# Decoder attention units: probability and next-row transposes taken in turn by halves

### What is the reference?

```python
def attention(Q, K, V, causal):
    d_k = Q.shape[-1]
    scores = jnp.einsum('bqd,bkd->bqk', Q, K) / jnp.sqrt(jnp.asarray(d_k, Q.dtype))
    if causal:
        mask = jnp.tril(jnp.ones((q_len, k_len), dtype=bool))
        scores = jnp.where(mask[None], scores, -jnp.inf)
    w = jax.nn.softmax(scores, axis=-1)
    return jnp.einsum('bqk,bkd->bqd', w, V)
sa = attention(y, y, y, causal=True)
y = layernorm(y + sa, g1, beta1)
ca = attention(y, Z, Z, causal=False)
y = layernorm(y + ca, g2, beta2)
h = jax.nn.relu(jnp.einsum('bsd,df->bsf', y, w1) + b1)
ff = jnp.einsum('bsf,fd->bsd', h, w2) + b2
y = layernorm(y + ff, g3, beta3)
```

### Which lines change?

On TensorE, units 0 to 7 now go by halves: probabilities of half 0, rows of unit n + 1 half 0, probabilities of half 1, rows of unit n + 1 half 1. On ScalarE the copy of the probabilities of half 1 moves behind both copies of the next rows. No instruction is added or removed apart from waits that repeat. The wait for dres_done thereby stands ahead of the probabilities of half 1.

```diff
-        def pe_unit_transposed(pe, n):
+        def pe_unit_transposed(pe, n, halves=range(U)):
             stage = n // UNITS
             at_least(pe, s("dres_done"), n - 1)
...
-            for v in range(U):
+            for v in halves:
                 pe.wait_ge(s("dy_ready"), U * n + v + 1)
...
-        def pe_unit_probs(pe, n):
+        def pe_unit_probs(pe, n, halves=range(U)):
...
-            for v in range(U):
+            for v in halves:
...
                 if n < 2 * UNITS:
-                    pe_unit_probs(pe, n)
+                    for v in range(U):
+                        pe_unit_probs(pe, n, (v,))
+                        pe_unit_transposed(pe, n + 1, (v,))
...
-                if n < LAST_UNIT:
+                if 2 * UNITS <= n < LAST_UNIT:
                     pe_unit_transposed(pe, n + 1)
...
                     act_unit_exp(act, n)
-                    for v in range(U):
-                        act_unit_probs(act, n, v)
+                    act_unit_probs(act, n, 0)
                     act_unit_transposed(act, n + 1)
+                    act_unit_probs(act, n, 1)
```

### Where does the old version spend its time?

One profiled execution on the slowest core, in us unless ns is written; L12 is line 12 of the kernel. 1 busy time (PEld: TensorE's weight loads), 2 busy tenths in 40 slices (PEclk: granted clock), 3 DMA queues, 4 the chain that ended last, 5 costly groups with the idle time before them and its releaser, 6 DMA issues. The chain is left out here.

```text
span 672.8 us, 14327 instructions
## 1 busy us (share of the span) xinstructions
PE 541.7 (81%) x3822; PEld 424.5 (63%) x3822; DVE 413.1 (61%) x1813; ACT 347.2 (52%) x1154; POOL 350.8 (52%) x590
## 2 busy tenths in 40 slices
PE   2978889889898998888978899828889951887990
PEld 1756667677776777676756677616776751666770
DVE  3565756666576566756547777458875657572333
ACT  2646556565665656564634566515674300455770
POOL 6343445646475565645536777613313256367661
PEclk9999999999999999999888999957999975688996
DMA  8009910097101001030021233060000001222315
GB/s 273 27 1 286 380 49 5 14 328 249 28 6 36 1 13 29 9 149 4 15 53 41 86 105 89 25 203 6 28 1 1 1 33 36 57 76 83 97 33 187
DMA packets 44166, 52.89 MB, mean 79 GB/s; under 512 B 5507, under 2 KB 28310, under 8 KB 43962
## 3 DMA queue, kind: packets, MB, share of 16 engines
q1 hardware_dynamic: 30266, 29.99, 14.7%
q10 hardware_dynamic: 9120, 12.99, 5.5%
q0 software_dynamic: 4704, 9.00, 3.9%
HBM read 24.35 MB, written 28.52 MB: 79 GB/s over the span
## 5 line engine op out<-in xcount | busy, mean ns | idle before, releaser
L670 POOL TENSOR_SCALAR ARENA<-ARENA,RCP 128x128 f32<-128x128 f32 (+1 forms) x256 | 107.8, 437 | 138.6 <-DVE RCP L635 138.6
L524 ACT ACTIVATE ARENA<-ARENA,NEGM 128x128 f32<-128x128 f32 (+1 forms) x256 | 114.1, 447 | 124.2 <-DVE NEGM L613 124.2
L613 DVE CUSTOM_DVE_ANT_0 ARENA<-bank,MB 128x128 f32<-128x128 f32 (+1 forms) x256 | 75.8, 351 | 14.5 <-PE bank L347 13.2
L324 PE MATMUL bank<-SPLITS 128*128 128x256 f32 x384 | 63.9, 303 | 12.8 <-DVE SPLITS L578 11.9
L726 POOL TENSOR_TENSOR RSTD<-MV,HALF 128x4 f32<-128x4 f32 (+1 forms) x32 | 31.2, 976 | 81.2 <-DVE MV L720 81.1
L324 PEld LDWEIGHTS bank<-SPLITS 128*128 128x128 f32 x384 | 50.5, 193 | 33.5 <-issue 18.6
L635 DVE RECIPROCAL RCP<-RSUM 128x4 f32<-128x4 f32 x64 | 11.4, 178 | 91.1 <-ACT ARENA L524 90.2
L531 DVE COPY ARENA<-bank 128x384 f32<-128x384 f32 x128 | 63.4, 537 | 3.3 <-PE bank L357 3.3
L347 PE MATMUL bank<-ARENA 64*128 64x128 f32 (+1 forms) x512 | 60.0, 353 | 6.2 <-ACT ARENA L475 6.1
L376 PE MATMUL bank<-ARENA 128*64 128x256 f32 (+1 forms) x512 | 56.5, 341 | 8.0 <-DVE ARENA L531 6.7
L357 PE MATMUL bank<-ident,ARENA 128*128 128x128 f32 x384 | 56.0, 282 | 1.6 <-POOL ARENA L670 0.9
(11 more groups left out here) (279 smaller groups left out, 1258.9 us busy)
## 6 DMA issues: line engine op xcount, KB each, us to landing
slots<-WT ACTq DMA_DIRECT2D x1, 8840.0 KB, 27.4
slots<-WT SPq DMA_DIRECT2D x1, 8320.0 KB, 31.0
RAW<-slots SPq DMA_DIRECT2D x39, 65.0 KB, 1.8
OWN<-slots SPq DMA_DIRECT2D x39, 65.0 KB, 1.9
W1RAW<-in_L_ffn_W SPq DMA_DIRECT2D x8, 256.0 KB
OWN<-in_L_ffn_b SPq DMA_DIRECT2D x1, 2048.0 KB, 7.4
CS<-in_ctx SPq DMA_DIRECT2D x8, 128.0 KB, 2.5
X<-in_x ACTq DMA_DIRECT2D x4, 256.0 KB, 11.3
```

What stands on the lines that cost most here:

```text
L324: last = pe.matmul(bK[:, side * N:(side + 1) * N], l[:, cols], r[:, tok:tok + N], start=k == 0, stop=k == 2)
L524: act.activation(SP[k][:, c:c + w], SP[k][:, c:c + w], ACT.Exp, bias=NEGM[k][:, i:i + 1], scale=-1.0, accum_out=RSUM[k][:, i:i + 1]).then_ ...
L613: dve.tensor_tensor_reduce(out=SP[k][:, c:c + w], in0=bS[i // 2][:, q * T:q * T + w], in1=m, scale=-DH ** -0.5, scalar=HUGE, op0=ALU.add, ...
L670: last = pool.tensor_scalar(SP[k][:, c:c + w], SP[k][:, c:c + w], RCP[k][:, i:i + 1], 1.0, ALU.mult, ALU.mult)
```

### How fast was the old version?

| what | value |
|---|---|
| median of 3 runs | 675.87 us (673.29 to 685.16) |
| profiled execution | 674.5 us, span 672.8 us |
| busy share of the span | PE 81%, DVE 61%, ACT 52%, POOL 52% |
| 485 to 495 us, of 10 us (stage 1) | PE 9.20, DVE 7.48, ACT 7.29 busy, clock 1.00 |
| 455 to 465 us, of 10 us (stage 0) | PE 7.44, DVE 9.13, ACT 5.13 busy, clock 0.84 |

### Did it help?

About level: a run takes 0.34% less time than it did.

The changed kernel took 674.35 us (median of 20 runs, 671.83 to 677.28) against 676.98 us before (20 runs, 673.11 to 685.16). The ratio is 0.9966 with a 95% interval of 0.9950 to 0.9982: about 2.3 us faster by the ratio (1.2 to 3.4; the two medians lie 2.63 us apart), a small gain that is clear of the noise. The one profiled execution has a span of 673.4 us, 0.6 us longer than the one before; its decoder began 1.84 us later (first transpose of rows at 450.53 instead of 448.69 us), ahead of anything the change touches, so the two spans can't be subtracted.

A forecast was written before the change was run, and what follows sets the result against it. The prediction took a ring of waits, with no engine full, to set the pace where the change acts. Gains of 2.0 + 0.3 less 0.9 made 1.4 us off about 676: 674.5 us, range 671.0 to 678.5.

The forecast's parts named there:

- Both orders are needed: Stage 1 path to the next scores: only both orders together remove half 1's probability copy and its wait; steps 6.98 to 6.51 us.
- Stage 1, forecast 4 x 0.5 = 2.0 us: Units 4 to 7: scores start about 0.55 us earlier, as half 1's probability copy leaves the path; 2.0 us gained.
- what would be left: Stage 1 row copy: ScalarE waits for half 0's row transposes, which start only after the residual; rows ready near 496.1.
- Unit 0, forecast 0.3 us gained: First unit of stage 0: it has no residual to wait for, so it gains perhaps 0.3 us.
- Units 1 to 3, forecast 0.3 us lost in each: Stage 0: half 1's probability transposes fall behind the late residual's wait and ahead of the scores; 0.9 us lost together.
- The sum, forecast 1.4 us: Whole kernel: 2.0 + 0.3 - 0.9 = 1.4 us gained in about 676, and what follows moves with it.
- The strongest counter-case: Seven units: residual gates each, as value products find half 1's probabilities copied last; about 0.4 us lost each, time 678.7 us.

### Why was the prediction right in time and partly wrong in its terms?

**The main cause.** The kernel became faster by 0.34% (0.18 to 0.50) because in the attention over the context (stage 1 of the decoder, its units 4 to 7) the second half's probability copy and the wait for its transposes left the path from the exponentials to the next scores. From the first probability copy to the next scores it was 2.22 us before and 1.74 us after, and the step from unit to unit fell from 6.98 to 6.51 us. The four units lost 2.30 us (28.12 to 25.82 us), against 2.3 us (1.2 to 3.4) measured on the whole. With the change in those units alone stage 1 took 25.83 us, and the kernel was 0.58% faster (0.36 to 0.79); with the change in units 0 to 3 alone (the causal attention, stage 0) stage 1 took 28.12 us, and the kernel did not move (0.9996, 0.9978 to 1.0013).

**Both orders are needed, and the reason is the forecast's.** Each engine works in program order. The Trainium skill states it, "PSUM — Partial Sum Buffer", section "Engine vs sequencer instructions": the queue of ScalarE is strictly first in, first out, and matmuls of TensorE start and finish in program order; the traces here agree. With TensorE's order alone changed, the transposes of the second half's probabilities came later, ScalarE stood 0.71 us in front of them, a step took 7.43 us and the kernel was 0.35% slower. With ScalarE's order alone changed, ScalarE stood 0.70 us in front of the rows, which TensorE still made last, and a step took 6.93 us. The kernel was 0.25% faster even so (0.03 to 0.47), of which stage 1 shows only 0.42 us; where the rest comes from, if it is there, is not shown. So the steps in the traces, and not the whole times, tell this kernel from the whole change.

**Stage 1, forecast 4 x 0.5 = 2.0 us, measured 2.30 us.** Units 5 to 7 gained 0.47 to 0.49 us. The forecast named what would be left, VectorE's addition of the residual, for which the row transposes wait, and it is there: a wait of TensorE of 0.27 us ends with the residual, and ScalarE waits 0.27 us behind it. Unit 4 gained 0.87 us: its residual ended at 483.91 us, and the transposes that it releases started at 483.97, behind the first half's probabilities without a wait.

**Unit 0, forecast 0.3 us gained: mis-sized, and nothing of it was kept.** The scores of unit 1 did come earlier, by 0.76 us between two traces in which the clock first rose after about 4 us (part of it may be the clock, which in the trace with the old order fell again in this unit). But the exponentials of unit 1 started 11.31 us after the first transposed rows in both, because VectorE took the maxima no earlier. Its program in that stage has the sum of the expert answers and the normalisation of unit 2's rows ahead of them: with the change the last part of that sum ran from 459.62 to 460.31 us, the normalisation, released by GpSimd's 1.32 us long reciprocal root, from 460.48 us on, and the maxima from 461.51 us on.

**Units 1 to 3, forecast 0.3 us lost in each: the step that failed.** The forecast took it that the second half's probability transposes, once they stand behind the wait for the residual and ahead of the scores, lengthen the way from the residual to the scores. With the granted clock at 1.00 they did not. In unit 2 TensorE took 0.91 us from the first row transposes to the scores, with the old order (469.87 to 470.78 us) as with the new (472.81 to 473.72 us): the transposes ran while ScalarE copied the first half's rows.

Unit 1 did pay, 0.64 us, and there the clock was low. The same way took 0.91 us with the old order, at clock 1.00, and 1.55 us with the new (465.53 to 467.08 us), at clock 0.50, where the seven transposes, of rows and of probabilities, filled all of the 1.55 us. The scores of unit 2 came 16.55 us after the first transposed rows in both traces with the whole change in that unit, instead of 15.90 to 15.91 us in the three with TensorE's old order. The residual of unit 1 ended 14.94 to 14.96 us after the first transposed rows in all six traces, and in these two the clock fell while TensorE waited for it. That the new order brings this fall, since it leaves TensorE less work ahead of the wait, is possible but not shown. With TensorE's order alone changed the scores came 16.62 us after the first transposed rows, at clock 1.00 and for another reason: ScalarE copied the second half's probabilities ahead of the rows, and TensorE waited 0.64 us for it.

Units 2 and 3 lost nothing: in the two traces with one stage changed their steps were 0.23 and 0.18 us shorter with the new order (5.39 to 5.16 and 5.97 to 5.79 us), though two traces of the old order lie 0.12 us apart in unit 3 (5.85 and 5.97 us). Counted from the end of the residual, the scores behind unit 3 started 1.72 us later before (474.91 to 476.63) and 1.63 us later after (477.86 to 479.49). A small gain for the same reason as in stage 1 is likely there. Together the three units took 0.64 - 0.23 - 0.18 = 0.23 us more in the two traces with one stage changed, not 0.9 us.

**The sum, forecast 1.4 us, was measured as 2.3 us (1.2 to 3.4).** The traces with one stage changed give 2.30 - 0.23 = 2.07 us: stage 1 gave 0.3 us more, and stage 0 cost about 0.2 us where a net 0.6 us was forecast. The one pair of traces before and after gives 28.96 - 27.94 = 1.02 us for stage 0 and so 1.28 us in all. That nearness to the forecast is chance: the granted clock of the changed kernel stood at 0.61 in a stretch of 4 us where another run with the same order had 0.99. The whole time, 674.5 us forecast and 674.35 us measured, was also met partly by luck: the forecast started from 675.87 us, the median of three runs, and twenty runs gave 676.98 us, so that a start 1.1 us too low made up for a gain that was too small.

**The strongest counter-case did not happen.** It was that all seven units are gated by the residual and lose 0.4 us each, because the products with the values find their probabilities copied last. The second half's probabilities were copied by 499.94 us, and the products with the values, which stand behind scores and returned rows on TensorE, began at 500.91 us.

### What carries over to other kernels?

When two engines pass blocks to each other in a ring, find which block the next lap needs first, and move it ahead on both engines: on one engine alone the saved work turns into a wait for the other, and TensorE alone even lost. Ask of every wait that goes along with the moved block what now stands behind it; here transposes moved behind a wait cost nothing while the clock was 1.00, as another engine's copy covered them (0.91 us to the scores in both orders), and the unit whose clock had fallen in a wait of 2.11 us came 0.64 us later. Split a small change by stage, compare stretches whose granted clock is alike, and read steps between equal marks inside one trace: steps of 6.5 us repeated to 0.02 us, while start times of the decoder lay 4 us apart between runs.

### What did the runs show of the hardware?

The same code met different courses of TensorE's clock. In the trace of the kernel before, the granted clock stood at 0.50, the 1.2 GHz level, for the first 9 us of the decoder's attention; with the order of units 0 to 3 unchanged and only later units changed it rose after about 3.5 us. That early difference cost nothing by the scores of unit 2, which came 15.90 and 15.91 us after the first transposed rows: VectorE's residual, on which they wait, ended 14.94 to 14.96 us after them in all six traces.

The clock fell again later, behind gaps in which TensorE was little busy: in the trace of the changed kernel TensorE worked 0.63 of the 3.00 us from 460 to 463, where the clock was still 1.00, and the clock was 0.50 from 465.03 to 471.53 us. The Trainium skill, "TensorE: Matmul & The Clock Gate", section "What's actually happening", says that the clock gate goes by how busy the engine has been recently; the fall agrees with that. The rise is not told by that alone here: TensorE was busy for 3.97 and 3.98 of the first 4.00 us in the traces before and after, and the clock then rose in the second and not in the first.

Between two traces of one order (27.94 and 27.27 us, 28.96 and 27.50 us) the course of the clock went with a difference of 0.7 to 1.5 us in stage 0, as much as the effect that was to be measured there. It lies in the step of unit 2, where the clock was low in the longer trace of each pair (0.81 against 1.00, 0.61 against 0.99).
